# Two attention layers and a small third one on eight cores: another opening of the first layer

## The chip, the cores and the metric

The kernel is one program on the 8 cores of one Trainium2 chip. Cores 0 to 3 are on one die, 4 to 7 on the other. The metric is the device time of the slowest core in microseconds (us). PE is TensorE (matmuls), DVE is VectorE, ACT is ScalarE, POOL is GpSimd, and SP is SyncE, which here only issues transfers. A core works on 128 of the 1,024 query rows (half a batch entry) and on all 256 context rows of that entry; the cores do not talk to each other.

## What is computed

```python
def attention(x, ctx, wq, bq, wk, bk, wv, bv, wo, bo, bias_k, bias_v):   # 16 heads of 128
    qh, kh, vh = (a @ w + b for a, w, b in ((x, wq, bq), (ctx, wk, bk), (ctx, wv, bv)))
    kh, vh = append(kh, bias_k), append(vh, bias_v)        # a 257th learned key and value
    return softmax(qh @ kh.T / sqrt(128)) @ vh @ wo + bo
x = x + attention(layer_norm(x), ctx, ...)                 # layer 1
x = x + attention(layer_norm(x), ctx, ...)                 # layer 2, own weights
x = x + gelu(layer_norm(x) @ w_fc1 + b_fc1) @ w_fc2 + b_fc2
x = layer_norm(x + grouped_attention(x, ctx, mask))        # 32 query heads of 8, 8 key heads
```

x is 4 x 256 x 256, the context 4 x 256 x 256, all in 32-bit floats.

## The kernel before

Each engine has its own hand-written stream of instructions, held together by semaphores. A layer's 16 heads are worked on as 8 groups G of two heads; groups 0 to 7 are layer 1, groups 8 to 15 layer 2. A group G has these jobs on PE:

- `query(G)` (L916): 4 plain 32-bit matmuls of 128 columns into bank Qb.
- the key job K(G) into bank Kb and the value job V(G) into bank Vb. Job 0 is plain 32-bit: 4 matmuls of 256 columns each for keys (L872) and for values (L879). All others go through `three` (L861 to L863), which takes both operands as a high and a low part and adds three fast matmuls, so 12 matmuls a job.
- `scores(G)` (6 matmuls into Sb), `turn_probs(G)` (4 transposes into PTb, L939), `sum_values(G)` (4 plain matmuls into Ob, L950) and `output(G)` (6 matmuls into Wb).

In the loop over G on PE stand, in this order: query(G+1), sum_values(G-1), the key and value jobs that `key_value_jobs(G)` lists as mid, turn_probs(G), scores(G+1), output(G-1). Before the change mid is V(1) in group 0 and K(G+1), V(G+1) in groups 1 to 6; the jobs of groups 8 to 11 are made around group 7, where layer 1 ends.

For a split job the other engines prepare the weights. ACT copies them to `wkvh`, the high part (`weights_hi`, L485), and POOL subtracts that from the raw weights and leaves `wkvl`, the low part (`split_wkv`, L354), then a row of vectors (`value_row`, L346). For J = 1 DVE makes the low part (L726). Out of Kb ACT makes keys_hi (`key_hi`, L477) and DVE keys_lo (`key_lo`, L663). The softmax goes DVE `row_max` (L649), ACT `exps` (L523), DVE `normalize` (L657), PE turn_probs, ACT `turned_out` (L531), which copies PTb into PT for sum_values. ACT also rounds wo (`output_weights_hi`, L491), the queries (`query_hi`, L501) and the sums (`output_hi`, L514). Each engine does its list in order, so what stands behind a wait waits with it.

SP issues all loads but x on one queue, in order. A group's key and value weights with their two bias rows are 768 KB (`load_wkv`, L273), wq and wo 256 KB each (L279, L285). The rings hold three of each. `load_wkv(J)` for J from 3 on waits until the ring's place is free: until the low part and the vrow of J-3 are made. What stands behind it in SP's list waits too. `rows` (L306, 832 KB) is needed first for the residual of layer 1. x comes from POOL's queue (L335); the context cT, the identity and the columns of scales and biases (cols) are loads of their own. LayerNorm of x (L690 to L696) is turned by two transposes (`turn_x`, L975), and ACT and DVE write it to hT (L536, L701), which query(0) reads.

## Time and profile before

| | before |
|---|---|
| time, median of 2 runs | 176.92 us (176.37 to 177.46) |
| the profiled execution, its time | 176.5 us |
| its span, slowest core (core 1) | 174.7 us |
| spans of the cores | 169.6 to 174.7 us |
| PE busy | 151.5 us (87%), 1212 matmul records |
| ACT, DVE, POOL busy | 107.6, 105.6, 79.7 us |
| read from HBM | 25.25 MB |

The span runs from the first to the last instruction of the slowest core; the time of the same execution is 1.8 us more. A plain 32-bit matmul leaves two records of PE in the trace. The slices of the page each cover a fortieth of the span, 4.4 us, and a digit is the busy share in tenths; a 9 is 90% or more.

### The profile page before, as it was taken

How to read it: one execution, taken by the hardware profiler on the slowest of the kernel's cores; microseconds unless marked ns; L12 is line 12 of the kernel's file. 1: busy time of each engine (PE TensorE's matmuls, PEld its weight loads, DVE VectorE, ACT ScalarE, POOL GpSimd, SP SyncE). 2: the span in 40 equal slices, each digit the busy share in tenths (PEclk: the TensorE clock that was granted, in tenths of full speed). 3: DMA queues.
4: the chain of work that ended last, by engine and by line, in shares of the span. 5: the costliest groups of instructions: out<-in, count | busy, mean ns of one | idle time of the engine just before them, and what ended most of it. 6: DMA issues, size and time to landing. Idle time of an engine off the chain costs nothing.

```text
span 174.7 us, 3545 instructions; the slowest of 8 cores (169.6 to 174.7 us)
## 1 busy us (share of the span) xinstructions
PE 151.5 (87%) x1212; PEld 137.9 (79%) x1212; DVE 105.6 (60%) x300; ACT 107.6 (62%) x292; POOL 79.7 (46%) x82
## 2 busy tenths in 40 slices
PE   0887498899999999999879999999869889699970
PEld 0676487899999999999869998999649678577740
DVE  0434578487767667556667797767340059878542
ACT  3152691968678677443584878666356539999710
POOL 2404770762762664938078369300059598000002
PEclk9999999999999999999999999999999888678885
DMA  6895899998594489404997023194000000000000
GB/s 156 218 305 205 235 295 303 347 302 267 217 281 136 186 271 259 166 0 95 246 300 231 20 110 120 63 293 188 0 0 4 0 2 0 0 4 2 0 4 32
DMA packets 8706, 25.61 MB, mean 147 GB/s; under 512 B 1104, under 2 KB 1616, under 8 KB 8432
## 3 DMA queue, kind: packets, MB, share of 16 engines
q1 hardware_dynamic: 8640, 25.25, 46.7%
q8 instruction: 10, 0.16, 0.4%
q0 software_dynamic: 48, 0.13, 0.3%
q14 instruction: 8, 0.07, 0.1%
HBM read 25.25 MB, written 0.13 MB: 145 GB/s over the span
## 4 chain that ended last, share of the span: by engine, by line
PE 51%; DMA 16%; ACT 12%; DVE 9%; SPq 4%; issue 4%; POOL 2%; POOLq 0%; ACTq 0%; DVEq 0%
DMA wkv_ring<-wkv_dram 9%; DMA wqo_ring<-wq_dram 7%; PE Ob L950 6%; ACT wqo_ring L608 5%; PE Qb L916 4%; PE Kb L861 3%; PE PTb L939 3%; PE Vb L861 3%; PE Vb L863 3%; PE Kb L862 3%; PE Vb L862 3%; PE Kb L863 3%; DVE prob L657 2%; PE Wb L1068 2%; ACT prob L523 2%
## 5 line engine op out<-in xcount | busy, mean ns | idle before, releaser
L354 POOL TENSOR_TENSOR wkvl<-wkv_ring,wkvh 128x1024 fp32r<-128x1024 f32 x14 | 35.0, 2501 | 39.7 <-ACT wkvh L485 36.5
L523 ACT ACTIVATE prob<-Sb,nmax 128x257 f32<-128x257 f32 x32 | 14.9, 473 | 17.2 <-DVE nmax L649 17.2
L485 ACT ACTIVATE wkvh<-wkv_ring 128x1024 fp32r<-128x1024 f32 x15 | 15.8, 1056 | 10.2 <-DMA wkv_ring<-wkv_dram 10.2
L861 PE MATMUL Kb<-cTh,wkvl 128*128 128x256 f32 x60 | 18.0, 300 | 1.6 <-issue 1.6
L916 PE MATMUL Qb<-hT,wqo_ring 128*128 128x128 f32 x128 | 17.1, 276 | 1.7 <-DMA wqo_ring<-wq_dram 1.7
L950 PE MATMUL Ob<-PT,values 128*128 128x128 f32 x128 | 17.2, 277 | 0.7 <-ACT PT L531 0.7
L916 PEld LDWEIGHTS Qb<-hT,wqo_ring 128*128 128x128 f32 x128 | 15.7, 191 | 2.1 <-DMA wqo_ring<-wq_dram 2.1
L861 PE MATMUL Vb<-wkvh,cTl 128*128 128x256 f32 x60 | 17.3, 289 | 0.0
L862 PE MATMUL Kb<-cTl,wkvh 128*128 128x256 f32 x60 | 16.9, 281 | 0.0
L862 PE MATMUL Vb<-wkvl,cTh 128*128 128x256 f32 x60 | 16.8, 280 | 0.0
L863 PE MATMUL Kb<-cTh,wkvh 128*128 128x256 f32 x60 | 16.8, 280 | 0.0
L863 PE MATMUL Vb<-wkvh,cTh 128*128 128x256 f32 x60 | 16.8, 279 | 0.0
L950 PEld LDWEIGHTS Ob<-PT,values 128*128 128x128 f32 x128 | 15.6, 192 | 1.2 <-ACT PT L531 1.1
L663 DVE TENSOR_TENSOR keys_lo<-Kb,keys_hi 128x512 fp32r<-128x512 f32 x16 | 11.0, 690 | 8.9 <-ACT keys_hi L477 8.9
L608 ACT ACTIVATE wqo_ring<-wqo_ring,gnmax 128x256 f32<-128x256 f32 x32 | 15.8, 502 | 0.0
L657 DVE TENSOR_SCALAR prob<-prob,rsum 128x256 f32<-128x256 f32 x32 | 14.8, 504 | 0.6
L346 POOL TENSOR_TENSOR vrow<-wkv_ring 128x256 f32<-128x256 f32 x16 | 13.0, 812 | 4.0 <-DMA wkv_ring<-wkv_dram 4.0
L654 DVE RECIPROCAL rsum<-sums 128x2 f32<-128x2 f32 x16 | 2.7, 166 | 19.7 <-ACT prob L523 19.7
L371 POOL TENSOR_SCALAR rstd<-mv 128x1 f32<-128x1 f32 x4 | 1.5, 380 | 27.6 <-DVE mv L692 27.6
L861 PEld LDWEIGHTS Kb<-cTh,wkvl 128*128 128x128 f32 x60 | 11.3, 189 | 2.0 <-issue 2.0
L939 PE MATMUL PTb<-ident,prob 128*128 128x128 f32 x64 | 9.9, 278 | 3.4 <-DVE prob L657 3.3
L477 ACT ACTIVATE keys_hi<-Kb 128x512 fp32r<-128x512 f32 x16 | 9.6, 599 | 5.2 <-PE Kb L863 5.2
(153 smaller groups left out, 434.2 us busy)
## 6 DMA issues: line engine op xcount, KB each, us to landing
wkv_ring<-wkv_dram SPq DMA_DIRECT2D x15, 768.0 KB, 7.1
wqo_ring<-wq_dram SPq DMA_DIRECT2D x16, 256.0 KB, 6.2
wqo_ring<-wo_dram SPq DMA_DIRECT2D x16, 256.0 KB, 4.1
wkv_ring<-w_dram SPq DMA_DIRECT2D x2, 1024.0 KB, 9.0
rows<-rows_dram SPq DMA_DIRECT2D x1, 832.0 KB, 10.5
wkv_ring<-wkv_dram SPq DMA_DIRECT2D x3, 256.0 KB, 5.7
gw<-gw_dram SPq DMA_DIRECT2D x1, 640.0 KB, 6.3
cT<-ctx_dram SPq DMA_DIRECT2D x1, 256.0 KB, 3.5
```

The lines of the kernel that those rows point to most:

```text
L346: pool.tensor_tensor(vrow[J % SPLIT_KV][:, :], raw[:, NKV:NKV + GC], raw[:, NKV + GC:NPKV], ALU.subtract).then_inc(vrow_ready, 1)
L354: pool.tensor_tensor(wkvl[i][:, :], wkv[J % RAW_KV][:, 0:NKV], wkvh[i][:, :].bitcast(F32), ALU.subtract).then_inc(wkv_lo, 1)
L485: act.activation(wkvh[J % SPLIT_KV][:, :], wkv[J % RAW_KV][:, 0:NKV], ACT.Copy).then_inc(wkv_hi, 1)
L523: act.activation(prob[:, h, :], Sb[h][:, 0:T1], ACT.Exp, bias=nmax[:, h:h + 1], accum_out=sums[:, h:h + 1]).then_inc(exp_done, 1)
L608: ins = act.activation(gprob[k % NPR][:, g, :], gprob[k % NPR][:, g, :], ACT.Exp, scale=-1.0, bias=gnmax[:, k, g:g + 1], accum_out=gsum[:, ...
L657: ins = dve.tensor_scalar(prob[:, h, 0:S], prob[:, h, 0:S], rsum[:, h:h + 1], None, ALU.mult)
L861: pe.matmul(out, w_lo, m_hi, start=first, stop=False)
L862: pe.matmul(out, w_hi, m_lo, start=False, stop=False)
L863: return pe.matmul(out, w_hi, m_hi, start=False, stop=final)
L916: ins = pe.matmul(Qb[:, h * Q:(h + 1) * Q], wk_at(wq[G % RAW_QO], kc, h), hT[:, kc, :], start=(kc == 0), stop=(kc == KC - 1))
L939: ins = pe.transpose(PTb[:, h, t, :], prob[:, h, t * P:(t + 1) * P], ident[:, :])
L950: ins = pe.matmul(Ob[:, h * Q:(h + 1) * Q], values[:, G % RING, t, h * K:(h + 1) * K], PT[G % 2][:, h, t, :], start=(t == 0), stop=(t == T ...
```

## The change

It concerns layer 1's opening and the order of its key jobs.

- Two merged first loads. `first` (512 KB: the context and the key weights of group 0) is SP's first issue; `small` (270 KB: x, the identity and cols) is ACT's first instruction and replaces POOL's load of x.
- DVE zeroes xn, and PE does seven matmuls of 256 columns on it (WARM) ahead of all others. Their result is not used; `normal(0)`, which writes xn, waits for them.
- Jobs 1 are plain 32-bit too (PLAIN = 2): K(1) and V(1) read the raw weights, and ACT's and DVE's splits for J = 1 are gone. For J = 2 the split is made in two halves, the keys' half by ACT and DVE, the values' half by ACT and POOL.
- turn_x(0) stands behind V(0).
- Keys are made a group ahead: mid is now V(G+1), K(G+2) in groups 0 to 6 and V(8) alone in group 7. ACT's `key_hi` of the loop is that of G+2, and DVE takes the values ahead of the keys.
- SP's order: the weights of J = 1 and 2 come in halves, the three wo loads come behind wkv 3, and `rows` behind wq 4. The residual's first sum on POOL moves from group 3 to group 5.

```diff
-    if G == 0:
-        return [("V", 1)], [], [], [], []
     if G < NG - 1:
-        return [("K", G + 1), ("V", G + 1)], [], [], [], []
+        return [("V", G + 1), ("K", G + 2)], [], [], [], []
     if G == NG - 1:
-        return [("K", 8), ("V", 8)], [("K", 9)], [("V", 9), ("K", 10), ("V", 10)], [("K", 11)], [("V", 11)]
+        return [("V", 8)], [("K", 9)], [("V", 9), ("K", 10), ("V", 10)], [("K", 11)], [("V", 11)]
...
+            sp.dma_start(first[:, :], first_d).then_inc(first_in, 16)
             sp.dma_start(wkv[0][:, half:NKV], wkv_d[0][:, half:NKV]).then_inc(wv0_in, 16)
             load_wq(0)
-            load_wkv(1)
+            sp.dma_start(wkv[1][:, 0:half], wkv_d[1][:, 0:half]).then_inc(wk1_in, 16)
+            load_wq(1)
             sp.dma_start(wkv[0][:, NKV:NPKV], wkv_d[0][:, NKV:NPKV]).then_inc(row0_in, 16)
-            load_wq(1)
-            load_wo(0)
-            load_wkv(2)
+            sp.dma_start(wkv[1][:, half:NPKV], wkv_d[1][:, half:NPKV]).then_inc(wkv_in[1], 16)
+            sp.dma_start(wkv[2][:, 0:half], wkv_d[2][:, 0:half]).then_inc(wk2_in, 16)
+            sp.dma_start(wkv[2][:, half:NPKV], wkv_d[2][:, half:NPKV]).then_inc(wkv_in[2], 16)
+            load_wq(2)
             load_wkv(3)
-            load_wq(2)
-            load_wo(1)
-            load_wo(2)
+            for G in range(RAW_QO):
+                load_wo(G)
...
+            act.dma_start(small[:, :], small_d).then_inc(small_in, 16)
+            key_hi(0)
+            act.wait_ge(first_in, 16)
+            act.activation(cTh[:, :, :], cT, ACT.Copy).then_inc(ctx_hi, 1)
             act.wait_ge(cols_scaled, LAYERS)
             h_turned(0, C_LS, C_LO)
-            key_hi(0)
-            weights_hi(1)
             query_hi(0)
-            weights_hi(2)
             key_hi(1)
+            first_split_keys()
...
+                if G == 0:
+                    first_split_values()
                 for kind, J in mid:
                     if kind == "K":
                         key_hi(J)
+                if G == 0:
+                    turned_out(G)
                 for J in early_splits(G):
                     weights_hi(J)
-                turned_out(G)
+                if G:
+                    turned_out(G)
...
+            pe.wait_ge(warm_ready, 1)
+            for i in range(WARM):
+                ins = pe.matmul(PTb_flat[:, 0:D], xn[:, 0:P], xn[:, :], start=True, stop=True)
+            ins.then_inc(warmed, 1)
+            pe.wait_ge(first_in, 16)
+            plain_keys(0, wk0)
+            pe.wait_ge(wv0_in, 16)
+            plain_values(0, wkv[0])
             turn_x(0)
-            first_keys_and_values("V")
             pe.wait_ge(h_out, 1)
             pe.wait_ge(h_out1, 1)
             query(0)
-            pe.wait_ge(ctx_lo, 1)
-            jobs([("K", 1)])
+            pe.wait_ge(wk1_in, 16)
+            plain_keys(1, wkv[1])
             scores(0)
```

PE's list from its start, before. The key job of 1 and the value job of 1 are split ones, of which the first row of each stands here; rows left out repeat them and the scores.

```order
L872 MATMUL Kb<-cT,wkv_ring 128x256 x4
L975 MATMUL Qb<-ident,xn 128x128
L975 MATMUL Ob<-ident,xn 128x128
L879 MATMUL Vb<-wkv_ring,cT 128x256 x4
L916 MATMUL Qb<-hT,wqo_ring 128x128 x4
L861 MATMUL Kb<-cTh,wkvl 128x256
...
L861 MATMUL Sb<-keys_hi,Ql 128x258
...
L916 MATMUL Qb<-hT,wqo_ring 128x128 x4
L861 MATMUL Vb<-wkvh,cTl 128x256
```

PE's list from its start, after, line numbers those of the changed kernel:

```order
L1031 MATMUL PTb<-xn 128x256 x7
L894 MATMUL Kb<-first 128x256 x4
L903 MATMUL Vb<-wkv_ring,first 128x256 x4
L1007 MATMUL Qb<-small,xn 128x128
L1007 MATMUL Ob<-small,xn 128x128
L948 MATMUL Qb<-hT,wqo_ring 128x128 x4
L894 MATMUL Kb<-first,wkv_ring 128x256 x4
L884 MATMUL Sb<-keys_hi,Ql 128x258
...
L948 MATMUL Qb<-hT,wqo_ring 128x128 x4
L903 MATMUL Vb<-wkv_ring,first 128x256 x4
L884 MATMUL Kb<-cTh,wkvl 128x256
```

Seven matmuls stand ahead, the transposes of xn (small holds the identity) stand behind the first value job, K(1) and V(1) have become single plain rows, and the first split job is now K(2), in group 0.

ACT's list before, from the turned x to the copy of PTb in group 0 and the first exponentials of group 1; wkvh is the high part of a group's weights, woh that of wo:

```order
L536 ACTIVATE hT<-Qb,cols 128x128
L477 ACTIVATE keys_hi<-Kb 128x2x256
L485 ACTIVATE wkvh<-wkv_ring 128x1024
L501 ACTIVATE Qh<-Qb,cols 128x128 x2
L485 ACTIVATE wkvh<-wkv_ring 128x1024
L477 ACTIVATE keys_hi<-Kb 128x2x256
L523 ACTIVATE prob,sums<-Sb,nmax 128x257 x2
L501 ACTIVATE Qh<-Qb,cols 128x128 x2
L491 ACTIVATE woh<-wqo_ring 128x512
L485 ACTIVATE wkvh<-wkv_ring 128x1024
L531 ACTIVATE PT<-PTb 128x512
L523 ACTIVATE prob,sums<-Sb,nmax 128x257 x2
```

ACT's list after, from the turned x to the whole copy of weights 3:

```order
L552 ACTIVATE hT<-Qb,small 128x128
L517 ACTIVATE Qh<-Qb,small 128x128 x2
L485 ACTIVATE keys_hi<-Kb 128x2x256
L489 ACTIVATE wkvh<-wkv_ring 128x512
L539 ACTIVATE prob,sums<-Sb,nmax 128x257 x2
L517 ACTIVATE Qh<-Qb,small 128x128 x2
L507 ACTIVATE woh<-wqo_ring 128x512
L493 ACTIVATE wkvh<-wkv_ring 128x512
L485 ACTIVATE keys_hi<-Kb 128x2x256
L547 ACTIVATE PT<-PTb 128x512
L501 ACTIVATE wkvh<-wkv_ring 128x1024
```

The two whole copies of weights 1 and 2 (128x1024) are gone from in front; two half copies (128x512) stand in their place, the second behind woh. The keys of group 2 are copied ahead of PTb, and the whole copy of weights 3 now stands behind it.

SP's list of loads before, from wq 0 to wq 3 (128x1536 is a group's key and value weights with their rows, 128x512 of wqo_ring a wq or a wo):

```order
L279 DMA wqo_ring<-wq_dram 128x512
L273 DMA wkv_ring<-wkv_dram 128x1536
L296 DMA wkv_ring<-wkv_dram 128x512
L279 DMA wqo_ring<-wq_dram 128x512
L285 DMA wqo_ring<-wo_dram 128x512
L273 DMA wkv_ring<-wkv_dram 128x1536 x2
L279 DMA wqo_ring<-wq_dram 128x512
L285 DMA wqo_ring<-wo_dram 128x512 x2
L305 DMA gmask<-gmask_dram 128x4
L306 DMA rows<-rows_dram 128x1664
L273 DMA wkv_ring<-wkv_dram 128x1536
L279 DMA wqo_ring<-wq_dram 128x512
```

The same after, from wq 1 to wq 3:

```order
L289 DMA wqo_ring<-wq_dram 128x512
L304 DMA wkv_ring<-wkv_dram 128x512
L305 DMA wkv_ring<-wkv_dram 128x1024
L306 DMA wkv_ring<-wkv_dram 128x512
L307 DMA wkv_ring<-wkv_dram 128x1024
L289 DMA wqo_ring<-wq_dram 128x512
L283 DMA wkv_ring<-wkv_dram 128x1536
L295 DMA wqo_ring<-wo_dram 128x512 x3
L313 DMA gmask<-gmask_dram 128x4
L283 DMA wkv_ring<-wkv_dram 128x1536
L289 DMA wqo_ring<-wq_dram 128x512
```

The loads of wo moved behind the fourth group's weights, and rows is no longer among them; it stands three loads further down than shown.

## Rows read from the trace of the kernel before

**Rows 1.** The page of before, slowest core: head, and parts of its 40 slices.

```profile
span 174.7 us, 3545 instructions; the slowest of 8 cores (169.6 to 174.7 us)
...
PE 151.5 (87%) x1212; PEld 137.9 (79%) x1212; DVE 105.6 (60%) x300; ACT 107.6 (62%) x292; POOL 79.7 (46%) x82
...
PEclk9999999999999999999999999999999888678885
```

**Rows 2.** Spans and mean granted clocks of two cores.

```profile
core 1: 174.7 us, clock 0.947
...
core 3: 169.6 us, clock 0.981
```

**Rows 3.** Waits of PE on core 1, 0 to 46 us: waiter, releaser, total, times, longest.

```profile
PE Kb L872 <- DMA wkv_ring<-wkv_dram: 4.9, 1, 4.9
...
PE Qb L916 <- DMA wqo_ring<-wq_dram: 1.7, 2, 1.5
PE Kb L861 <- issue: 1.6, 1, 1.6
```

**Rows 4.** Timeline of core 1, opening: start, duration, engine, line, tiles; idle before.

```profile
4.92 3.75 PE L872 MATMUL Kb<-cT,wkv_ring 128*128 128x256 f32 x8 [4.92 <-DMA wkv_ring<-wkv_dram]
...
8.72 0.42 PE L975 MATMUL Ob<-ident,xn 128*128 128x128 f32 x1
...
8.93 2.64 PE L879 MATMUL Vb<-wkv_ring,cT 128*128 128x256 f32 x8
...
9.26 0.41 DVE L701 TENSOR_SCALAR hT<-Ob,cols 128x128 f32<-128x128 f32 x1 [0.67 <-PE Ob L975]
...
11.41 1.05 PE L916 MATMUL Qb<-hT,wqo_ring 128*128 128x128 f32 x8
```

**Rows 5.** Windows of core 1: busy us per engine, clock, DMA share, GB/s.

```profile
0.00:12.00 12.00, 7.08 (x24) 5.67 (x25) 3.02 (x9) 3.19 (x5) 3.07 (x12) 1.00 0.79 219
12.00:16.00 4.00, 2.19 (x18) 1.82 (x16) 2.43 (x4) 1.24 (x3) 2.47 (x2) 1.00 0.75 263
...
24.00:32.00 8.00, 6.50 (x56) 6.30 (x55) 5.01 (x12) 4.42 (x13) 2.38 (x3) 1.00 0.98 304
36.00:78.00 42.00, 41.96 (x356) 41.20 (x355) 29.26 (x72) 28.01 (x67) 24.76 (x19) 1.00 0.65 208
```

**Rows 6.** Chain that ended last, core 1, in order of time: start, duration, work.

```profile
19.38 11.95 DMA wqo_ring<-wq_dram
...
38.35 0.89 PE Qb L916 x8
...
53.11 0.12 PE Kb L861
...
55.94 0.44 PE PTb L939 x4
...
57.82 0.89 PE Qb L916 x8
...
78.83 0.91 PE Qb L916 x8
```

**Rows 7.** Timeline of one steady group on core 1, same columns as rows 4.

```profile
48.57 1.05 ACT L485 ACTIVATE wkvh<-wkv_ring 128x1024 fp32r<-128x1024 f32 x1
...
49.70 2.54 POOL L354 TENSOR_TENSOR wkvl<-wkv_ring,wkvh 128x1024 fp32r<-128x1024 f32 x1 [2.53 <-ACT wkvh L485]
...
49.93 0.60 ACT L531 ACTIVATE PT<-PTb 128x512 f32<-128x512 f32 x1 [0.31 <-PE PTb L939]
...
50.66 0.76 DVE L649 TENSOR_REDUCE nmax<-Sb 128x1 f32<-128x257 f32 x2
```

**Rows 8.** The fastest core, 3, timeline: its queries of groups 4 and 8.

```profile
35.73 1.05 PE L916 MATMUL Qb<-hT,wqo_ring 128*128 128x128 f32 x8
...
76.19 1.05 PE L916 MATMUL Qb<-hT,wqo_ring 128*128 128x128 f32 x8
```

**Rows 9.** Windows of core 1 again, near the end.

```profile
136.00:150.00 14.00, 11.33 (x64) 9.39 (x63) 8.36 (x36) 9.16 (x31) 9.64 (x6) 0.83 0.00 1
```

More of the change, by code:

```diff
@@ L112, in sems @@
             return [sem(f"{name}{i}") for i in range(n)]
-        x, xb = sb("x", [P, D]), sb("xb", [P, D])
-        ident, cols, rows = sb("ident", [P, P]), sb("cols", [P, NCOLS]), sb("rows", [P, NROWS])
-        cT, cTh, cTl = sb("cT", [P, KC, S]), sb("cTh", [P, KC, S], F32R), sb("cTl", [P, KC, S], F32R)
+        small, xb = sb("small", [P, NSMALL]), sb("xb", [P, D])
+        x, ident, cols = small[:, 0:I_SMALL], small[:, I_SMALL:C_SMALL], small[:, C_SMALL:NSMALL]
+        rows = sb("rows", [P, NROWS])
+        first = sb("first", [P, KC * S + KC * GC])
+        cT = first[:, 0:KC * S].rearrange("p (k t) -> p k t", k=KC)
+        wk0 = first[:, KC * S:]
+        cTh, cTl = sb("cTh", [P, KC, S], F32R), sb("cTl", [P, KC, S], F32R)
         mask, gmask = sb("mask", [P, S]), sb("gmask", [P, GR])
@@ L309, in _ @@
                 load_wq(J - 1)
+                if J == RAW_KV + 2:
+                    sp.dma_start(rows[:, :], rows_d).then_inc(rows_in, 16)
                 if J >= RAW_QO + 2:
@@ L738, in _ @@
                     output_lo(G - 1)
+                early, after = ("V", "K") if G < NG - 1 else ("K", "V")
                 for kind, J in mid:
-                    if kind == "K":
-                        key_lo(J)
+                    if kind == early:
+                        (key_lo if kind == "K" else value_out)(J)
                 if G < LAST:
@@ L744, in _ @@
                 for kind, J in mid:
-                    if kind == "V":
-                        value_out(J)
+                    if kind == after:
+                        (key_lo if kind == "K" else value_out)(J)
                 if G == NG:
@@ L938, in turn_probs @@
                     for t in range(TC):
-                        ins = pe.transpose(PTb[:, h, t, :], prob[:, h, t * P:(t + 1) * P], ident[:, :])
+                        ins = pe.transpose(PTb[:, h, t, :], prob[:, h, t * P:(t + 1) * P], ident)
                 ins.then_inc(p_turned, 1)
@@ L974, in turn_rows @@
                 for kc, out in enumerate((Qb, Ob)):
[L975 removed]
+                    ins = pe.transpose(out[:, 0:Q], src[:, kc * P:(kc + 1) * P], ident)
                 ins.then_inc(done, 1)
@@ L1201 @@
     }
+    columns = np.concatenate(cols, 1)
     shared = {n: np.ascontiguousarray(a) for n, a in shared.items()}
@@ L1206 @@
         own = slice(half * Q, (half + 1) * Q)
+        ctx = feature_major(f("ctx_2048")[b].T).reshape(P, -1)
         per_core.append({
-            "x": np.ascontiguousarray(f("x")[b, own]),
-            "ctx": np.ascontiguousarray(feature_major(f("ctx_2048")[b].T)),
+            "small": np.ascontiguousarray(np.concatenate([f("x")[b, own], np.eye(P, dtype=np.float32), columns], 1)),
+            "first": np.ascontiguousarray(np.concatenate([ctx, wkv[0][:, 0:KC * GC]], 1)),
             "mask": np.ascontiguousarray(f("mask_Bx1xSxS2_ff0")[b, 0, own]),
         })
-    order = ["x", "ctx", "wkv", "wq", "wo", "cols", "rows", "mask", "ident", "w1", "w2", "gw", "gmask"]
+    order = ["small", "first", "wkv", "wq", "wo", "rows", "mask", "w1", "w2", "gw", "gmask"]
     nc = bacc.Bacc("TRN2", target_bir_lowering=False, num_devices=NCORES)
```

136 lines of the change are left out of this document (72 added, 64 removed).

## Prediction

> **What bounds the kernel now.** I read the page first [rows 1]: PE is busy 87% of a span of 174.7 us, the others 60% or less, so the time is PE's work plus the stretches in which PE is idle or slow. The windows say where these are [rows 5]. From 36 to 78 us PE is busy 41.96 of 42 us at a granted clock of 1.00 while the transfers take 0.65: layer 1 from group 4 on is bound by PE alone. Before that the transfers bind. Their share is 0.79 over the first 12 us and 0.98 from 24 to 32 us, and PE is busy only 6.50 of those 8 us. The waits of PE name the holes [rows 3]: 4.9 us until the first key weights are there, 1.6 us before the first split key job, 1.7 us for wq loads. The chain has the reason for the last [rows 6]: the wq load issued at 19.38 us took 11.95 us to land, behind the 832 KB of rows among others. The timeline adds a loss that the waits don't show [rows 4]: the first plain key job took 3.75 us and the value job 2.64. A query is the same kind of job with half the columns and takes 0.89 us on the chain [rows 6], so a plain job of 256 columns is 1.78 us at the full clock (2.4 GHz); the first ran at the lower level, 1.2 GHz, whatever the window's 1.00 says. PE had done nothing before it.
>
> The cores differ only by their openings. Core 1 starts the query of group 4 at 38.35 us and that of group 8 at 78.83 [rows 6], 40.48 apart; core 3 starts them at 35.73 and 76.19 [rows 8], 40.46 apart. The spans are 174.7 and 169.6 us [rows 2]: what stands behind the query of group 8 takes 95.9 and 93.4 us. So the question is when query(4) starts, and what the new order of jobs does between there and query(8).
>
> **The warm-up.** A matmul of 256 columns costs 3.75/4 = 0.94 us at the low clock and 0.45 us at the full one. Seven are 3.1 to 6.6 us. They can start at about 1.2 us (SP's first issue is at 0.7; the DVE write of xn has no row, below 0.8 us by the nmax row of twice its size [rows 7]), so they end between 4.3 and 7.8 us; with the clock rising in the middle, 6.3. The first keys started at 4.92 us with 512 KB and x on the way; now 782 KB must land, about 5.4 us. So K(0) starts at 6.3 (5.4 to 7.8), and if the clock is up it ends at 8.1 and V(0) at 9.9, against 11.41 now. The moved turn_x costs a gap: from the transpose at 8.72 to the end of DVE's part of hT at 9.67 [rows 4] are 1 us that V(0) covered and nothing covers now. Query(0) runs 11.1 to 12.0, plain K(1) to 13.8, scores(0) to 14.5, query(1) 15.4, plain V(1) to 17.2, split K(2) to 18.6. K+V of a split pair is 55.94 - 53.11 = 2.83 us [rows 6], 1.41 each, so two plain jobs add 2 x (1.78 - 1.41) = 0.74 us to PE, for which the splits of J = 1 and the 1.6 us wait ahead of K(1) go. turn_probs(0) takes 0.44 us [rows 6], scores and output have six matmuls of the split kind, half a job or 0.7, and sum_values is of the query's kind, 0.89. So PE is through turn_probs(0), scores(1) and query(2) at 20.6.
>
> **The transfers and ACT's new list.** Ahead of and with wo 0 stand 4,622 KB, 4.73 MB. The first 12 us moved 219 GB/s, 2.63 MB; the other 2.10 MB at the 304 GB/s of a full stretch [rows 5] take 6.9 us: 18.9 (at 347 or 263 GB/s between 18.1 and 20.0). ACT waits for wo 0 with everything behind it: woh, the values' half of weights 2, keys_hi of 2, the copy of PTb. These are four copies of 128x512, 0.55 to 0.60 us each by the PT row [rows 7], so pt_out(0) comes at 21.2 and PE's sum_values(0) waits some 0.6 us. Then ACT copies weights 3 (1.05 us) until 22.3 and POOL subtracts for 2.54 [rows 7]: 24.9. PE has done sum_values(0) and V(2) by 23.5 and waits 1.4 us for K(3), which ends at 26.3. turn_probs(1), scores(2) and output(0), 1.84 us, bring query(3) to 28.2. Wq 3 has 6,158 KB ahead of and with it, 1.57 MB more than wo 0: 24.1 us, hidden, because rows is no longer ahead. A full group is (57.82 - 38.35)/3 = 6.49 us [rows 6], so query(4) starts at 34.7. If nothing waited, PE's work alone from 6.3 us on (five key jobs, four value jobs, four queries and the rest, 25.3 us) gives 31.6; a late load or a low clock gives 37. I take 34.7, nearer the middle, since both delays come from rows.
>
> **Keys a group ahead.** Between query(4) and query(8) PE has one key job less, 1.41 us, because K(4) is done already and K(8) lies in group 6. Two covers shrink. (1) keys_hi and weights_hi stand before the PTb copy in ACT and now wait for K(G+2), which ends where turn_probs starts: 0.27 (release) + 0.5 + 1.0 + 0.60 puts PT 2.4 us behind that start, where it was about 1.2. sum_values comes 2.8 us behind it in groups with a query in between, so it is hidden; in group 7 there is no query and it comes 0.9 us earlier, so PE waits 0.4 to 0.5 us. (2) K(G+3) needs its low part a group sooner. ACT's copy ends 1.8 us behind turn_probs, POOL's 2.54 later, at 4.4; K(G+3) comes at 2.8 + 0.89 + 1.41 = 5.1. Cover 0.7 us, nothing lost. DVE's row_max comes 0.25 us later, behind keys_lo; turn_probs has over 1 us to spare in full groups. In group 7 the loss of K(8) leaves it as late as the PT copy, so these don't add. The residual on POOL, 0.8 us, comes behind a finished split. Sum: 40.48 - 1.41 + 0.4 = 39.5, and query(8) starts at 74.2 on a core without mishap.
>
> **Sum.** With core 1's 95.9 us behind it the span is 170.1, and 1.8 us around it (176.5 - 174.7) makes 171.9. But the time is that of the slowest of eight openings. Those of cores 1 and 3 now lie 2.6 us apart; with less waiting for loads I keep a scatter of about 1 us for the latest: 172.9. The median of the runs shown, 176.92, is 0.4 above the profiled execution's 176.5; that makes 173.3, and I state 173.0, a gain of 3.9 us or 2.2%. The main case's own range is 171.3 to 174.9.
>
> **Rivals.** *The opening runs nearer PE's work alone* (wo 0 lands at 18 and the split of 3 is covered): query(4) at 33, 1.7 earlier: 171.3 and down to 170. Against it stands ACT's list with four copies behind a load.
>
> *The warm-up doesn't do what it says.* The clock comes late, or falls again in PE's waits: K(0) at 1.2 GHz costs 1.97 us more, V(0) from 0.86 (2.64 less 1.78) to 1.97, together some 3.3, of which the wait for wo 0 takes about 1. 173.0 + 2.3 = 175.3, within 2%. For it: V(0), with a whole key job ahead of it, was still partly slow. Against it: seven matmuls and the key job stand ahead of V(0) now, all without a gap.
>
> *The transfers take it all.* Both kernels need the same bytes but rows by about 28 us. If wo 0 came only at 22 us, each step behind it is 3 us late: 176. Against it: the queue never runs empty, SP's list holds 3.4 MB ahead of its first wait.
>
> *Slower: the split of weights is late in every group.* If ACT's and POOL's part of K(G+3) took not 4.4 but 6.4 us, each of the six groups 1 to 6 waits 1.3 us: +7.8, 180.8. It decides at 1.9 us beyond the rows (0.7 of cover and 7.5/6 a group to be 2% slower). The pair of rows [rows 7] speaks against it.
>
> *Slower: the denser die loses clock.* Core 1 has a granted clock of 0.83 between 136 and 150 us [rows 9]. If that fell on the dense 42 us, they would be 42/0.83 = 50.6: 173.0 + 8.6 = 181.6. The row at 1.00 [rows 5] speaks against it: PE is as dense there already. The Trainium skill's page TensorE: Matmul & The Clock Gate, section Part 1, says that a peak-current limit takes a die to 13/16 of the clock soon after the third of its cores starts dense matmuls. By that rule the dense stretch would be at 0.81 in both kernels; the trace doesn't agree, it shows the level only late.
>
> **Chances.** Main case 0.58, nearer-to-PE 0.12, warm-up late 0.12, transfers 0.08, split late 0.06, clock 0.04. A measurement of this kernel can tell about 2% from no change, so the lines are 173.4 and 180.5 us. Of the main case a good two thirds lie under 173.4, 0.42; with the second case faster has 0.54. Same is 0.16 + 0.12 + 0.08 = 0.36, slower 0.10. The range holds the main case, most of the nearer-to-PE case and the two middle ones to 176: 170.8 to 176.0, with the two slow cases and the tails outside.
>
> **What would show it.** Right: the plain key and value jobs at about 1.8 us each; no wait ahead of K(1); a wait of ACT for wo 0 near 18 us with a wait of PE for K(3) behind it; query(4) at 34 to 36 us and query(8) 39.5 us later; in groups 1 to 6 no waits of PE. Wrong: K(0) at 3 us or more; PE idle before key jobs at L884 in every group, waiting for POOL; a granted clock below 1 before 78 us on several cores; a new wait around query(8) that eats the lead, or stretches behind it longer than 96 us.

## The result and the profile after

The changed kernel takes 185.28 us (median of 11 executions, 184.26 to 186.36), the kernel before beside it 176.45 (10 executions, 175.15 to 177.81). The ratio is 1.052 (95% interval 1.047 to 1.057): 8.8 us slower, where 173.0 and a gain of 3.9 were forecast.
The page of the changed kernel, its slowest core, 7, against [rows 1]:

```profile
span 182.9 us, 3542 instructions; the slowest of 8 cores (180.8 to 182.9 us)
...
PE 168.5 (92%) x1218; PEld 155.9 (85%) x1218; DVE 110.1 (60%) x301; ACT 107.8 (59%) x292; POOL 74.6 (41%) x81
...
PEclk9998888888888888888888888888888888888898
```

PE has six records more and is busy 17.0 us longer. The row of the clock says why: three slices at 9, then 8 for all but one of the rest, where before had 9 for 31 slices. The windows of core 7 give the size, in the columns of [rows 5]:

```profile
0.00:8.00 8.00, 6.67 (x16) 4.81 (x17) 0.45 (x2) 1.28 (x1) 0.29 (x5) 1.00 0.66 170
8.00:12.00 4.00, 3.59 (x18) 2.92 (x16) 2.05 (x8) 1.42 (x3) 2.00 (x7) 0.98 0.99 302
12.00:16.00 4.00, 3.79 (x20) 3.47 (x21) 2.08 (x5) 1.07 (x4) 1.06 (x2) 0.81 0.98 333
...
36.00:78.00 42.00, 42.00 (x312) 41.54 (x311) 29.34 (x65) 26.65 (x64) 23.21 (x18) 0.81 0.62 205
```

From 12 us on PE is granted 0.81 of its clock. In the same 42 us it gets through 312 matmul records, where core 1 before had 356. All eight cores of this execution fall to 0.81 between 11.4 and 12.2 us and come back at about 172. The timeline of core 7, with the columns of [rows 4], shows what PE had done until then, and two queries (groups 4 and 8) on which the sum rests:

```profile
1.17 6.32 PE L1031 MATMUL PTb<-xn 128*128 128x256 f32 x14 [1.17 <-DVE xn L731]
7.65 1.99 PE L894 MATMUL Kb<-first 128*128 128x256 f32 x8 [0.16 <-DMA first<-first_dram]
9.48 1.89 PE L903 MATMUL Vb<-wkv_ring,first 128*128 128x256 f32 x8
...
12.21 1.35 PE L948 MATMUL Qb<-hT,wqo_ring 128*128 128x128 f32 x8 [0.62 <-ACT hT L552]
13.39 2.28 PE L894 MATMUL Kb<-first,wkv_ring 128*128 128x256 f32 x8
...
37.34 1.24 PE L948 MATMUL Qb<-hT,wqo_ring 128*128 128x128 f32 x8
...
82.04 1.24 PE L948 MATMUL Qb<-hT,wqo_ring 128*128 128x128 f32 x8
```

The step that the warm-ups were made for works: the first key job takes 1.99 us instead of 3.75, the value job 1.89 instead of 2.64, and PE no longer waits in the opening (0.2 us for the first load, 0.6 for hT, nothing else up to 78 us). Then the third plain job, of the same 256 columns, takes 2.28 us, and the query 1.24 instead of 1.05. The changed kernel is PE's own work from 1.2 us to the end of layer 1, at a lower clock.

### The profile page after: what moved, and what is told of

It reads as the page before. It is cut to its first block, busy times and chain, and to the rows that moved or that the text cites. A ratio compares the mean times of both kernels' runs of the same rounds, so it can differ in the third digit from the quotient of the medians.

```text
span 182.9 us, 3542 instructions; the slowest of 8 cores (180.8 to 182.9 us)
## 1 busy us (share of the span) xinstructions
PE 168.5 (92%) x1218; PEld 155.9 (85%) x1218; DVE 110.1 (60%) x301; ACT 107.8 (59%) x292; POOL 74.6 (41%) x81
## 4 chain that ended last, share of the span: by engine, by line
PE 74%; ACT 11%; DMA 8%; DVE 2%; issue 2%; POOL 1%; POOLq 0%; SPq 0%; DVEq 0%; ACTq 0%
PE Ob L982 10%; PE Qb L948 8%; ACT wqo_ring L629 8%; PE PTb L971 4%; DMA wkv_ring<-wkv_dram 4%; PE Vb L886 4%; PE Vb L885 4%; PE Kb L886 4%; PE Kb L885 4%; PE Vb L884 4%; PE Kb L884 4%; DMA first<-first_dram 4%; PE Wb L884 2%; PE Wb L1105 2%; PE Kb L894 2%; PE Wb L885 2%
## 5 line engine op out<-in xcount | busy, mean ns | idle before, releaser
L362 POOL TENSOR_TENSOR wkvl<-wkv_ring,wkvh 128x1024 fp32r<-128x1024 f32 (+1 forms) x14 | 32.4, 2317 | 47.7 <-ACT wkvh L501 40.8
L539 ACT ACTIVATE prob<-Sb,nmax 128x257 f32<-128x257 f32 x32 | 14.9, 473 | 11.4 <-DVE nmax L670 10.9
L982 PE MATMUL Ob<-PT,values 128*128 128x128 f32 x128 | 20.2, 311 | 0.7 <-ACT PT L547 0.7
L948 PE MATMUL Qb<-hT,wqo_ring 128*128 128x128 f32 x128 | 19.9, 308 | 0.6 <-ACT hT L552 0.6
L982 PEld LDWEIGHTS Ob<-PT,values 128*128 128x128 f32 x128 | 18.4, 223 | 1.2 <-ACT PT L547 1.1
L678 DVE TENSOR_SCALAR prob<-prob,rsum 128x256 f32<-128x256 f32 x32 | 19.0, 633 | 0.6
L948 PEld LDWEIGHTS Qb<-hT,wqo_ring 128*128 128x128 f32 x128 | 18.4, 222 | 0.9 <-ACT hT L552 0.9
L884 PE MATMUL Vb<-wkvh,cTl 128*128 128x256 f32 x56 | 18.2, 325 | 0.0
L684 DVE TENSOR_TENSOR keys_lo<-Kb,keys_hi 128x512 fp32r<-128x512 f32 x16 | 11.1, 691 | 11.9 <-ACT keys_hi L485 11.9
L501 ACT ACTIVATE wkvh<-wkv_ring 128x1024 fp32r<-128x1024 f32 x13 | 13.7, 1054 | 2.2 <-DMA wkv_ring<-wkv_dram 2.2
L354 POOL TENSOR_TENSOR vrow<-wkv_ring 128x256 f32<-128x256 f32 x16 | 12.2, 762 | 2.5 <-DMA wkv_ring<-wkv_dram 2.5
L670 DVE TENSOR_REDUCE nmax<-Sb 128x1 f32<-128x257 f32 x32 | 12.0, 417 | 0.7 <-PE Sb L886 0.6
L884 PEld LDWEIGHTS Kb<-cTh,wkvl 128*128 128x128 f32 x56 | 12.3, 220 | 0.0
```

The costliest lines, as they stand in the source:

```text
L354: pool.tensor_tensor(vrow[J % SPLIT_KV][:, :], raw[:, NKV:NKV + GC], raw[:, NKV + GC:NPKV], ALU.subtract).then_inc(vrow_ready, 1)
L362: pool.tensor_tensor(wkvl[i][:, part], wkv[J % RAW_KV][:, part], wkvh[i][:, part].bitcast(F32), ALU.subtract).then_inc(wkv_lo, 1)
L501: act.activation(wkvh[J % SPLIT_KV][:, :], wkv[J % RAW_KV][:, 0:NKV], ACT.Copy).then_inc(wkv_hi, 1)
L539: act.activation(prob[:, h, :], Sb[h][:, 0:T1], ACT.Exp, bias=nmax[:, h:h + 1], accum_out=sums[:, h:h + 1]).then_inc(exp_done, 1)
L670: ins = dve.tensor_reduce(nmax[:, h:h + 1], Sb[h][:, 0:T1], AX.X, ALU.max, negate=True)
L678: ins = dve.tensor_scalar(prob[:, h, 0:S], prob[:, h, 0:S], rsum[:, h:h + 1], None, ALU.mult)
```

## The experiments

The eighteen runs went to five chips. In the tables "pairs" is the number of pairs whose two cores had a mean clock of at most 0.90 (0.81 to 0.85, and once 0.88; "fallen" below), out of all pairs in all executions.

**Is it the warm-ups, alone and in both kernels?** Without them, nothing else changed:

```diff
-            pe.wait_ge(warm_ready, 1)
-            for i in range(WARM):
-                ins = pe.matmul(PTb_flat[:, 0:D], xn[:, 0:P], xn[:, :], start=True, stop=True)
-            ins.then_inc(warmed, 1)
```

> The changed kernel without its seven warm-up matmuls (and without the zeroing of xn and the wait for them); all else stays. Theory W, the warm-ups bring the clock to 0.81: without them no core reads 0.81 before 78 us, PE's first keys run near 3.7 us again, the query of group 8 starts at 75 to 77 us and the time is 172 to 175 us. Theory D, the dense plain jobs or the dense schedule bring it: the clock still falls to 0.81 on most cores, some us later than 11.5, and the time is 183 to 187 us.

The same four lines put ahead of the first key job of the kernel before:

```diff
+            for i in range(7):
+                ins = pe.matmul(PTb_flat[:, 0:D], xn[:, 0:P], xn[:, :], start=True, stop=True)
             first_keys_and_values("K")
```

> The kernel before with the seven warm-up matmuls on a zeroed xn ahead of its first key job, nothing else. Theory W: 0.81 is granted from about 11 to 12 us on in most cores, and 42 dense us become 51, so 183 to 188 us. Theory D: the clock stays at 1.00 in the first 78 us, and the time is that of before or 1 to 2 us less, 174 to 177 us.

With `WARM = 3` and `WARM = 5` instead of 7:

> The changed kernel with three warm-up matmuls in place of seven, about 2.8 us of them, done before the first load has landed. Theory W: fewer of them leave the clock alone or leave some runs and dies alone, 172 to 176 us in such runs. Theory D: 0.81 from 11 to 14 us on as in the changed kernel, 184 to 186 us.

> The changed kernel with five warm-up matmuls, about 4.7 us at the low clock, ended at 5.9 us, before the first load lands. If what counts is that the clock has risen before the first keys, it lies between three and seven: some executions, or some pairs of cores, at 0.81 with 184 to 186 us, the others at 172 to 175 us. If the number of matmuls decides gradually, the 0.81 level would come in all of them or in none.

| kernel | median us | ratio (95%) | pairs |
|---|---|---|---|
| changed | 185.28 | 1.052 (1.047 to 1.057) | 43 of 48 |
| changed, no warm-ups | 174.63 | 0.992 (0.989 to 0.995) | 2 of 44 |
| changed, 3 warm-ups | 174.74 | 0.993 (0.989 to 0.997) | 1 of 40 |
| changed, 5 warm-ups | 185.37 | 1.045 (1.035 to 1.055) | 6 of 12 |
| before with 7 warm-ups | 188.10 | 1.067 (1.060 to 1.074) | 11 of 20 |

On the chip of the runs without, with 3 and of before with 7 the kernel before had 2 of 76 pairs, and on the chip of 5 warm-ups 0 of 28. So seven matmuls on zeros, 5 to 6 us of PE's time ahead of everything, are the whole loss, in either kernel. The fall keeps to pairs. Cores 2 and 3, 6 and 7 of the kernel before with warm-ups have it, the other two pairs do not (spans and clocks by core):

```profile
core 0: 168.8 us, clock 0.996
core 1: 173.1 us, clock 0.988
core 2: 183.6 us, clock 0.822
core 3: 186.3 us, clock 0.825
core 4: 174.8 us, clock 0.961
core 5: 169.9 us, clock 0.985
core 6: 183.0 us, clock 0.822
core 7: 185.5 us, clock 0.834
```

**When, and what must stand behind the warm-ups?** Three edits. The warm-ups moved behind the wait for the first load:

```diff
+            pe.wait_ge(first_in, 16)
             pe.wait_ge(warm_ready, 1)
             for i in range(WARM):
...
-            pe.wait_ge(first_in, 16)
             plain_keys(0, wk0)
```

> The changed kernel with its seven warm-up matmuls moved behind the wait for the first load, so that they run from about 7 us on. Theory F, what decides is how early the cores reach the full clock with work on them, so that 0.81 follows when it is reached near 6 us: the clock now rises at 9 to 13 us as without warm-ups, no 0.81 before 78 us, and the time is that of e1 plus 3 to 6 us of matmuls that bring nothing, 177 to 181 us. Theory S, a solid stretch of matmuls at the start brings 0.81 wherever it lies: 0.81 from 15 to 18 us on and 188 to 192 us.

The warm-ups where they were, but a pause behind them:

```diff
             pe.wait_ge(first_in, 16)
+            pe.wait_ge(*landed(1))
             plain_keys(0, wk0)
```

> The changed kernel with its seven warm-ups in place, but PE then waits until the weights of group 1 have landed (about 13 us) before it makes its first keys. Theory A, the warm-ups alone bring 0.81: it is granted from 11 to 12 us on, 189 to 193 us. Theory B, it takes real jobs at the full clock straight behind them: no 0.81 before 78 us, the clock falls to 0.5 in the pause or stays, and the time is 179 to 183 us.

And `WARM = 18`:

> The changed kernel with 18 warm-up matmuls instead of seven, so that TensorE multiplies zeros from about 1.2 to about 16.8 us (7.5 and eleven times 0.85) and only then starts the first key job. Theory B (the fall to 0.81 needs real operands straight behind the warm-ups): the clock stays at its full level through all the zeros and falls to 0.81 only some microseconds behind the first key job, at 18 to 23. Rival F2 (any TensorE work without a break brings it, zeros too, and the run with a pause had none only because the work broke off): the clock falls to 0.81 at 11 to 12 us, among the zeros. Time in both cases: 185 plus most of the 9.3 us by which the first key job is late, 191 to 195.

The late warm-ups (189.55 us, 7 of 16 pairs) moved the fall with them where it came; the theory that it takes a clock that is up near 6 us is out, though it came in fewer pairs. Core 2 of that run, windows as above:

```profile
12.00:16.00 4.00, 3.53 (x18) 2.85 (x16) 1.36 (x4) 1.49 (x3) 0.72 (x1) 1.00 0.59 196
16.00:20.00 4.00, 3.85 (x22) 3.54 (x23) 1.85 (x5) 1.20 (x4) 0.00 (x0) 0.85 0.88 305
20.00:24.00 4.00, 4.00 (x25) 3.67 (x24) 3.33 (x10) 3.10 (x10) 0.00 (x0) 0.81 0.25 89
```

The cores 2 and 3 fell at 16.6 to 16.8 us instead of 11.4 to 12.2: their first key jobs begin at 11.7 and 12.2 us, behind the warm-ups and at full clock (1.89 us). On the other cores it begins at 10.6 to 13.2, just so, and none of them falls before 138 us in this execution. With the pause PE stood 8 us, and no pair had fallen before 141 us in the profiled execution, none of 12 by the means (181.06 us, ratio 1.022, 1.016 to 1.029). The timeline of its core 0 and the windows of its core 7:

```profile
1.17 5.17 PE L1031 MATMUL PTb<-xn 128*128 128x256 f32 x14 [1.17 <-DVE xn L731]
14.35 3.75 PE L894 MATMUL Kb<-first 128*128 128x256 f32 x8 [8.00 <-DMA wkv_ring<-wkv_dram]
```

```profile
8.00:12.00 4.00, 0.00 (x0) 0.00 (x0) 0.41 (x1) 0.00 (x0) 1.59 (x6) 0.56 1.03 307
12.00:16.00 4.00, 2.50 (x6) 2.06 (x7) 0.00 (x0) 0.00 (x0) 0.72 (x1) 0.50 0.63 211
...
36.00:78.00 42.00, 41.41 (x351) 40.66 (x350) 32.76 (x76) 30.00 (x75) 24.53 (x18) 1.00 0.89 255
```

The clock had gone to its lower level, 1.2 GHz, in the pause, and the first key job is as slow as before (3.75 us). Its 42 dense microseconds on all eight cores stay at 1.00. The 4.0 us by which this kernel is slower than the one before beside it (177.1) are not the 0.81: it starts its first key job only at 13.3 to 14.4.

With 18 warm-ups PE works on zeros without a break until 11.6 us (the eleven more took about 0.45 us each; I had expected 0.85, so all my times of that expectation are 5 us late). Core 4, whose pair fell, timeline and windows:

```profile
1.17 10.45 PE L1031 MATMUL PTb<-xn 128*128 128x256 f32 x36 [1.17 <-DVE xn L731]
11.46 1.89 PE L894 MATMUL Kb<-first 128*128 128x256 f32 x8
```

```profile
12.00:16.00 4.00, 3.38 (x18) 2.74 (x16) 1.36 (x4) 1.57 (x3) 1.39 (x2) 1.00 0.81 279
16.00:20.00 4.00, 4.00 (x28) 3.79 (x29) 2.15 (x5) 1.74 (x4) 0.00 (x0) 1.00 0.83 216
20.00:24.00 4.00, 4.00 (x26) 3.71 (x25) 3.48 (x11) 2.64 (x8) 0.42 (x1) 0.84 0.63 187
```

Nothing falls among the zeros; one pair falls at 20.7 us, 9 us behind the first key job, and the other three never (187.53 us, 3 of 16 pairs). On all eight cores PE works without a break from 1.2 us until past the first key job, about 5 us of it on zeros at full clock, and none falls before 20 us. So zeros alone don't bring it, and unbroken work alone doesn't either. Whether the late fall has to do with the warm-ups isn't shown: on this chip the kernel before, without any, had 18 of 36 pairs (below).

Together the runs say this. On chips on which the kernel before stays up, the fall came where real work began straight behind the warm-ups, when the clock was already up: in 43 of 48 pairs of the changed kernel when that was at 6 to 8 us (11 of 20 in the kernel before), in 7 of 16 when it was at 11 to 13 us. Why it was rarer there is open, and so is what in the real work does it. The run with 5 warm-ups fits: its pairs (0, 1) and (6, 7), which stayed up in the opening, are those in which a core had dropped to 1.2 GHz at 7.4 to 7.9 us while it waited for the first load.

The Trainium skill (page TensorE: Matmul & The Clock Gate, section Part 1) says that all-zero operands do not trip its peak-current limit. The run with 18 warm-ups agrees, with its 1.00 through the zeros.

**What is the rest of the change worth?** With the clock out of the way 1.4 us are left of 3.9 (174.63 beside 176.06, the medians of the executions without a fallen pair). Four runs price the parts. The keys back in their own group, in the changed kernel and in the one without warm-ups:

```diff
+    if G == 0:
+        return [("V", 1)], [], [], [], []
     if G < NG - 1:
-        return [("V", G + 1), ("K", G + 2)], [], [], [], []
+        return [("K", G + 1), ("V", G + 1)], [], [], [], []
```

> The changed kernel with its key jobs back in their own group (K(G+1), V(G+1) in groups 1 to 6, K(8) in group 7), warm-ups and plain jobs kept. Theories W and that of the plain jobs: the clock falls to 0.81 at 11 to 12 us all the same, 184 to 187 us. A theory by which the keys made ahead are what makes the opening too dense: the clock stays at 1.00, 173 to 177 us.

> The changed kernel without its warm-ups and with each group's key job back in the group that uses it (K(G+1) made in group G, ahead of V(G+1), as in the kernel before). It prices the keys made a group ahead at full clock. The prediction's own price (the stall of 1.41 us by key job K(8) goes, 0.4 us comes for the short group): 1.0 us slower than without warm-ups alone, 176.0, and query(4) to query(8) 41.4 instead of 40.4. Rival (the short group 7 gives back all of it, since query(4) to query(8) took 40.4 in the run without warm-ups and 40.5 in the kernel before): the same time within 0.4 us, 174.6 to 175.4, query(4) to query(8) 40.4, and on core 3 the stall of K(8) back at about 1.4 us.

At 0.81 it gave 187.0 (4 executions, 15 of 16 pairs, ratio 1.064), 1.7 more than with the keys ahead. At full clock, by the two executions without a fallen pair, it took 175.58 and 176.54, beside 174.47 for the merged loads with wo 0 early on the same chip (below), and in its profile the query of group 4 stands 22.9 us behind that of group 0 on most cores, against 22.3 without warm-ups alone; from there to group 8's it takes 40.45 us against 40.36. So by the traces the keys ahead are worth 0.6 us in the opening and 0.1 in groups 4 to 7; the times, two executions, differ by 1.1 to 2.1 us, of which 0.2 may be wo 0's, and the rest isn't placed. At 0.81 the same stretch of groups 4 to 7 takes 45.9 us with the keys back and 44.7 with them ahead: there the keys ahead gain 1.2 us. PE is slower there and the others are not (ACT's copy of wo takes 0.63 us in either), which fits a chain of theirs that is late only for a fast PE. Such lateness shows in the waits of PE at full clock between 50 and 80 us, core 3 without warm-ups:

```profile
PE PTb L969 <- DVE prob L678: 0.3, 1, 0.3
PE Ob L980 <- ACT PT L547: 0.3, 1, 0.3
PE Kb L882 <- DVE keys_lo L684: 0.2, 1, 0.2
```

The first two stand in group 7 (at 65.8 and 63.0 us), which has lost its key job: two steps of the softmax chain come too late in it, where one was expected. The third stands at 75.4 us, ahead of the last key job before the query of group 8. With the keys back, cores 3 and 7 have none of the three. They are 0.7 of the 1.3 us that are given back out of K(8)'s 1.41; the rest isn't placed.

The first loads split as before, on top of taking out the warm-ups, and then wo 0 issued ahead of group 2's halves, in both forms of the first loads:

```diff
-            sp.dma_start(first[:, :], first_d).then_inc(first_in, 16)
+            sp.dma_start(first[:, 0:KC * S], first_d[:, 0:KC * S]).then_inc(first_in, 16)
+            sp.dma_start(first[:, KC * S:], first_d[:, KC * S:]).then_inc(wk0_in, 16)
+            sp.dma_start(small[:, D:], small_d[:, D:]).then_inc(small_in, 16)
...
+            pool.dma_start(small[:, 0:D], small_d[:, 0:D]).then_inc(x_in, 16)
...
+            load_wo(0)
             sp.dma_start(wkv[2][:, 0:half], wkv_d[2][:, 0:half]).then_inc(wk2_in, 16)
```

> The changed kernel without warm-ups and with the first loads as before (context and first key weights as two loads, x from POOL, identity and columns as one load behind them); plain jobs, load order and keys ahead stay. If the merged loads cost the 1.5 to 2 us by which the first keys start later in e1 than before: first keys at 4.9 us and 172.5 to 174 us. If the opening is bound by the later loads (wo 0 and weights 3), the start of the first keys is worth nothing: 174.5 to 175.5 us, as e1.

> The changed kernel without its seven warm-up matmuls, and with group 0's output weights (wo 0) issued on SP ahead of the two halves of group 2's key/value weights instead of behind group 3's; nothing else changes. Theory A (without the warm-ups the change is worth only 1.1 us because its gain of the first 20 us is lost again where ScalarE waits for wo 0, which lands at about 21 in the runs without warm-ups): ScalarE's wait of some 2 us for wo 0 goes, query(3) and query(4) come 1 to 1.5 us earlier (query(4) at 33.5 to 36.0 instead of 34.5 to 37.3), and the run comes to 173 to 174. Rival C (all cores' transfers are the limit of the opening, in whatever order: each transfer put earlier makes another one late): TensorE then waits for group 2's keys and values by about as much, query(4) stays at 34.5 to 37.3, and the run at 174.5 to 175.5.

> As the run before it (no warm-ups, wo 0 issued ahead of group 2's halves), but with the first loads split as in the kernel before (context and first key weights apart, x from GpSimd's queue, identity and columns behind them). Theory A: the first key job starts at 4.5 to 5.8 and nothing behind it takes the lead away any more: 172 to 173.5. Rival C (transfers take it all): 174.5, as with the split loads alone (174.65).

> The kernel with split first loads, wo 0 early and no warm-ups once more (172.1 in a comparison in which the kernel before was disturbed in every execution, so that no ratio could be had). Theory A: 172 to 172.7 again and, if the kernel before is undisturbed at 176 to 177, a ratio of 0.974 to 0.980. Rival (that comparison's chip was quicker by itself): 173.5 to 174.5, ratio 0.985 to 0.99.

| kernel (no warm-ups) | median us | K(0) starts | query(0) | query(4) |
|---|---|---|---|---|
| merged loads | 174.63 | 5.8 to 7.5 | 11.9 to 14.9 | 34.5 to 37.3 |
| merged, wo 0 early | 174.47 | 5.5 to 7.8 | 12.1 to 14.8 | 34.4 to 37.1 |
| split loads | 174.65 | 4.5 to 5.8 | 11.2 to 12.7 | 35.3 to 36.9 |
| split, wo 0 early | 172.10, again 172.29 | 4.4 to 5.8 | 11.2 to 14.1 | 33.6 to 36.4 |

The first and third row were timed on a chip each, and the kernel of the first row took 174.13 on yet another (below), so what each part alone gives, at most 0.2 us here, can't be told from nothing. Both together give 2.3 to 2.5 against the first row; on the one chip on which the second and the last were timed side by side, the split is worth 2.4. Split, the first key job starts 1.5 us earlier, but on core 1 ACT and then PE wait (waits up to 38 us of the split loads alone):

```profile
ACT woh L511 <- DMA wqo_ring<-wo_dram: 2.3, 1, 2.3
...
PE Ob L984 <- ACT PT L551: 1.3, 1, 1.3
...
PE Kb L886 <- POOL wkvl L366: 0.8, 1, 0.8
```

With merged loads and no warm-ups there is hardly such a wait to take away (0.3 and 0.4 us of ACT on two cores), since the opening is late enough for wo 0: the expectation for it failed, and the 22.3 us from query(0) to query(4) are PE's work. With both, core 1 reads:

```profile
5.24 3.75 PE L897 MATMUL Kb<-first 128*128 128x256 f32 x8 [5.24 <-DMA first<-first_dram]
...
12.12 1.14 PE L951 MATMUL Qb<-hT,wqo_ring 128*128 128x128 f32 x8 [0.63 <-ACT hT L557]
...
34.40 1.05 PE L951 MATMUL Qb<-hT,wqo_ring 128*128 128x128 f32 x8
```

This version beats both kernels. A ratio with an interval could not be had, since the kernel before beside it had fallen pairs in nearly every execution; against the three of its executions there that had none (175.16, 176.26, 176.71) the second run's 172.29 is 0.977.

**Three warm-ups on top of it**, so that the first key job would be quick as well:

> The first loads split as in the kernel before, wo 0 issued ahead of group 2's halves, and three warm-up matmuls instead of none or seven. The first key job then starts at 4.6 to 5.2, at full clock almost from the start, and takes 2.0 to 2.6 us instead of 3.7. Theory A (TensorE's own work from query(0) to query(4) takes 22.3 us whenever it starts, so every microsecond by which query(0) is earlier comes out at the end): query(0) at 10.0 to 11.5 or later by the wait for x's statistics, 170.5 to 171.8. Rival (the earlier clock is lost again in a wait for wkv 1, wq 0 or wo 0): query(4) as without warm-ups, 33.6 to 34.7, and 172 to 173. Rival S (three warm-ups straight before real work are enough now that the first load lands earlier): pairs at 0.81 from about 10 us, 182 to 184.

172.94 us, 0 of 20 pairs: no fall, and no gain. On core 1 the warm-ups end at 4.11, PE stands 0.84 us, and the first key job takes 3.75 us all the same; on four cores it took 2.0 to 3.4. The rival had the time right, but not the reason: on core 1 the clock was not lost in a later wait, it had not yet risen.

**Is it the kernel or the chip?** The kernel before and the changed one, each unchanged, side by side, and each once more on a fifth chip (the changed one there without warm-ups):

> The kernel before, unchanged, for a profile beside the three runs that follow. In the comparison of the runs with wo 0 issued early, its nine executions all had at least one pair of cores at a mean clock of 0.82 to 0.84 and took 187.7, where in the earlier comparisons only one of 26 did. If this chip behaves as in the earlier comparisons: 175.5 to 177, no 0.81 before 127 us. If as in the last: 187 to 188, and the pairs concerned then fall to 0.81 within the first 25 us, after their first key and value jobs, and come back some 160 us later; a fall that begins later than 25 us would mean that TensorE's dense middle part brings it too, which the warm-ups theory excludes.

> The changed kernel, unchanged, on the same chip as the run of the kernel before beside it. Theory (seven warm-ups and real work straight behind them make the pairs of cores fall to 0.81): 184 to 186 with most or all pairs at 0.82 to 0.84, from 11 to 12 us, whatever the kernel before does on this chip. Rival (it is the chip and not the kernel that decides, and both kernels fall or none): the number of pairs at 0.82 to 0.84 is the same in both kernels, and with none the changed kernel takes 172 to 173.

> The kernel before once more, for a trace of an execution in which pairs of its cores fall (12 of its 13 executions were disturbed so in one comparison and none of 17 in another, so it hangs on the chip met). If disturbed, theory L (the fall comes in the opening, behind the first key and value jobs and the first query, once TensorE's work no longer breaks off): the fallen pairs read 0.81 from 15 to 30 us until some 160 us later, and these are the pairs whose cores waited least in their opening. Rival M (TensorE's dense middle brings it): 0.81 begins behind 36 us. If undisturbed, 175 to 177 and no 0.81 ahead of 127 us, and the question stays open.

> The changed kernel without warm-ups once more, beside the kernel before, on another chip than the first time. Theory (without warm-ups the changed opening is no more prone to the fall than the kernel before): at most as many disturbed executions as the kernel before beside it, the others at 174 to 175.5. Rival (the denser opening alone makes it more prone): more disturbed executions than the kernel before.

| chip | kernel before, pairs | beside it |
|---|---|---|
| first | 2 of 76 | the first table; changed with keys back 15 of 16 |
| second | 0 of 28 | late warm-ups 7 of 16, 5 warm-ups 6 of 12, pause 0 of 12, split loads 0 of 16 |
| third | 18 of 36 | 18 warm-ups 3 of 16, keys back without warm-ups 4 of 20, wo 0 early 0 of 20, split and wo 0 early 0 of 20 |
| fourth | 15 of 52 | changed 9 of 12, split and wo 0 early 0 of 20, with 3 warm-ups 0 of 20 |
| fifth | 0 of 80 | no warm-ups 0 of 12 |

Both are true. On the third and fourth chip the kernel before falls too, with medians of 187.73 and 186.13, while the changed opening with none or 3 warm-ups and the keys ahead didn't (0 of 80 pairs there, all with wo 0 early; with the keys back it did, 4 of 20). Seven warm-ups with real work straight behind them bring it on every chip on which they ran. (The expectation of the last run of the kernel before counts 12 of 13 and 17 executions; it is 10 of 13 on the fourth chip and 7 on the second.) In the fourth chip's runs the changed kernel took 185.20. Why the kernel before falls on two chips is open: of its two further profiles one is of the fourth chip, but of an execution without a fall (spans up to 173.4 us), and the other of the fifth, which had none (up to 174.4), so no trace shows where in it the fall begins. Without warm-ups the changed kernel took 174.13 on the fifth chip (ratio 0.982, 0.969 to 0.995) and 0.992 on the first.

## Why the prediction was wrong

**The step that failed is the clock.** The prediction had this very outcome as its last rival, "the denser die loses clock", 181.6 us, and gave it 0.04 on the ground that "the row at 1.00 speaks against it: PE is as dense there already". That reading of [rows 5] was the error. The row shows that dense work at 36 to 78 us stays at 1.00 in a kernel whose clock came up by itself and whose PE stood still between its first jobs. It shows nothing of a PE that is busy on all eight cores from 1.2 us on. The pause run has the same dense stretch at 1.00 and the changed kernel has it at 0.81, so it isn't the density there that decides but what stands ahead. The warm-ups were priced by when they end and by the clock that they bring forward; that they could take the clock away from all that follows had no term. The rival was also placed wrongly: it was charged to the 42 dense microseconds. Core 7 of both profiled runs, changed and without warm-ups (the rows of the latter: spans 182.9 and 173.7):

```profile
7.07 3.78 PE L892 MATMUL Kb<-first 128*128 128x256 f32 x8 [7.07 <-DMA first<-first_dram]
...
14.57 1.14 PE L946 MATMUL Qb<-hT,wqo_ring 128*128 128x128 f32 x8 [0.63 <-ACT hT L552]
...
37.21 1.05 PE L946 MATMUL Qb<-hT,wqo_ring 128*128 128x128 f32 x8
...
77.57 1.05 PE L946 MATMUL Qb<-hT,wqo_ring 128*128 128x128 f32 x8
```

| stretch | changed | no warm-ups | difference |
|---|---|---|---|
| to query(0) | 12.21 | 14.57 | -2.4 |
| query(0) to query(4) | 25.13 | 22.64 | +2.5 |
| query(4) to query(8) | 44.70 | 40.36 | +4.3 |
| behind query(8) | 100.9 | 96.1 | +4.7 |
| span | 182.9 | 173.7 | +9.2 |

The warm-ups' gain of 2.4 us is real and is lost more than four times over. A group takes 7.47 us instead of 6.49, a factor of 1.15 and not 1/0.81, and the loss goes on to the end of layer 2, which the rival had left out.

The Trainium skill's peak-current rule (page TensorE: Matmul & The Clock Gate, section Part 1) names the level, 13/16, and the trace agrees with it, 0.81 on all eight cores. It puts it on a whole die once a third core is dense; here it is pairs (cores 2, 3, 6, 7 above, two of each die), and three dense cores of a die aren't enough in the kernel without warm-ups (2 of 44 pairs). The prediction had set the rule aside because before's dense stretch read 1.00. That stretch does contradict the rule as it stands, but not the limit that it describes.

**Had the clock stayed, the time would have come out, in part by luck.** One execution of the changed kernel on the fourth chip had only the pair of cores 2 and 3 fallen. Its other six cores, with all the change's parts, had spans of 168.4 to 171.4 us at clocks of 0.97 to 1.00. With the 1.8 us around the span that is 173.2, and 173.0 was forecast. No trace was kept of it, but core 0 of the run with 5 warm-ups is such a core: its clock came up at 7.0 us and stayed, and its query(0) begins at 10.92.

```profile
19.46 0.63 ACT L507 ACTIVATE woh<-wqo_ring 128x512 fp32r<-128x512 f32 x1 [2.07 <-DMA wqo_ring<-wo_dram]
21.64 1.16 PE L982 MATMUL Ob<-PT,values 128*128 128x128 f32 x8 [1.03 <-ACT PT L547]
25.05 0.39 PE L884 MATMUL Kb<-cTh,wkvl 128*128 128x256 f32 x1 [0.85 <-POOL wkvl L362]
34.97 1.05 PE L948 MATMUL Qb<-hT,wqo_ring 128*128 128x128 f32 x8
```

Its span is 168.8 us, where a core without mishap was to take 170.1: query(4) is right to 0.3 us, query(4) to query(8) takes 0.9 longer than forecast (40.37), and what stands behind takes 93.5 instead of 95.9, where the 95.9 was read from core 1 of before, which has the late 0.81 of [rows 9] that this core has not. The two errors offset in part. Step by step:

- *K(0) at 6.3 us, ending at 8.1.* The warm-ups ended at 6.2 to 7.5 and K(0) began at 6.2 to 7.7, since the first load was there only by 5.5 to 7.8 us (K(0)'s starts without warm-ups) and not by 5.4. Its time, 1.9 to 2.0 us, was near the 1.8 forecast. The late load was inside the stated 5.4 to 7.8.
- *Query(0) at 11.1.* 10.7 to 12.2, as the gap of turn_x was (0.62 us of wait for hT).
- *ACT waits for wo 0 to 18.9, PE 0.6 and then 1.4 us.* Right in mechanism and place where query(0) is as early as forecast and the clock is up: to 19.5, 1.0 and 0.85 us above, 24.05 us from query(0) to query(4) where the forecast had 23.6 (34.7 - 11.1). In the changed kernel itself ACT waits 0.6 to 2.3 us on all eight cores, but PE, at 0.81, is late enough not to wait for the copy of PTb. Without warm-ups query(0) is later, ACT's wait is gone or 0.4 us, PE waits 0.4 to 0.8 us for the split of K(3) alone, and the stretch takes 22.3 to 22.7 us.
- *Keys a group ahead: 1.41 gained, 0.4 given back.* The mechanism was right, the place too (group 7), the size off: 40.45 to 40.36 us, so 1.3 were given back.
- *The gain from the early clock.* Right by itself; without it the rest is 0.8%, near what the rival "the warm-up doesn't do what it says" had (175.3; 174.63 without them).
- *The two load rivals and the late split of weights* didn't occur: groups of 6.50 us without waits at full clock.

## What to carry to other kernels

Price a warm-up not only by what it costs and saves, but run the kernel with and without it, and read the granted clock of every core to the end of the kernel: 5 us on zeros moved the following 160 us to 0.81. A stretch at 1.00 in the kernel before says what that kernel's opening allows, not what its density allows. And when the opening has several late things in a row (first load, wo 0, the split), mending one gives nothing until the next is mended too: 174.63 with neither, 174.65 and 174.47 with one, 172.1 with both.
